# A two-layer Fourier convolution on one core: in the first pass, a quarter of the subtractions that split x into two float16 parts move from VectorE to GpSimd

## The chip, the cores and the metric

The kernel runs on one core of a Trainium2 chip (trn2). The metric is the device time of one execution in microseconds, the median of several executions. Engine names are those of the profile: PE is TensorE (PEld its weight loads), DVE is VectorE, ACT is ScalarE, POOL is GpSimd, SP is SyncE, which here only issues DMAs.

## The reference

x has shape 8 x 256 x 256 x 64 (image, height, width, channel) in float32. Two layers follow one another; each normalizes x in 32 groups of two channels, takes a 2-D Fourier transform, keeps the lowest modes (16 x 16 in layer 0, 32 x 32 in layer 1), multiplies them by complex weights across channels, transforms back, adds a linear map of the channels, and adds the result to x:

```python
x = x + _L0_conv_ref(_gn(x), L0_conv_conv, L0_conv_skip_kernel, L0_conv_skip_bias)
x = x + _L1_conv_ref(_gn(x), L1_conv_fw1, L1_conv_fw2, L1_conv_W, L1_conv_b)
```

Only the start of this work bears on the change: the truncated Fourier transform of x over height, and the sums of products of channels from which the group statistics come.

## The kernel before, in words

The kernel has four stages: pass_1 reads x once and makes for each image its low Fourier modes and the 64 x 64 sums of products of channels ("gram"); norm_0 and mix_project work on the modes alone; pass_2 reads x again and writes the output. The change lies in pass_1.

pass_1 goes over 8 images, each in 8 **steps** of 16 columns (CW) of each half of the width. A step has four **pieces** i = 0 to 3 (two halves of the height hh, two halves of the width blk), each a tile of 128 partitions x 1024 values (16 columns x 64 channels). Numbers of pieces and steps below count from 0. For each piece:

- SP loads it as float32 into `stage[t % 2][i]` once the tile's last user is through, that is when the low part of the piece two steps back is made (L133 to L140; the wait is on `low`).
- ACT rounds it to float16, the **high part** (`split` of ACT, L151), and counts up `high`. Piece 0 also waits until PE is done with the parts buffer two steps back (`parts_used`).
- DVE subtracts that from the float32 value and stores the float16 rest, the **low part** (`split` of DVE, L237), and counts up `low`.

PE then makes, for each of two column halves of the step, `row_products` (L314, 12 matmuls, 6 for hh = 0 and 6 for hh = 1) and `gram_products` (L330, 32 matmuls). In the first column half the six matmuls of hh = 0 wait for the low parts of pieces 0 and 1, and the six of hh = 1 for those of pieces 2 and 3:

```python
pe.wait_ge(low, (b * STEPS + t) * QUADS + 2 * (hh + 1) + 2 * QUADS)
```

ACT and DVE also empty PE's results: `take_rows` (ACT for the first column half, L158; DVE for the second, L245), and, from the second image on, work for the image before: in steps 0 to 3 PE transposes its rows (`turn`, L343) and ACT (L166) and DVE (L253) take two turns each per step; in steps 4 and 5 PE makes `columns` (L356); step 6 has nothing more; in step 7 PE makes `turn_columns` (L365), and ACT and DVE take the modes (L177, L269), which ACT's queue stores (L184).

The order on every engine is written out by hand in that engine's `image`. While PE works on step t, ACT and DVE make the parts of step t+1. ACT's order in a step t is: piece 0 of the step ahead, take_rows, take_turn, pieces 1, 2 and 3, take_turn. DVE's is: piece 0, take_turn, pieces 1, 2 and 3, take_rows, take_turn. So nothing of a step's pieces 1 to 3 is split before ACT has taken the rows of the step that PE is in. POOL has no work in pass_1.

The functions `images` loop over the images in pairs, so that after images 2, 4 and 6 the program of PE, ACT and DVE goes back or out of a loop.

Of the kernel before, what the change touches and what calls it, by code (L numbers as in the profile page):

```python
# [27 lines left out]
ALU = mybir.AluOpType  # L28
# [4 lines left out]
C = 64  # L33
# [6 lines left out]

CW = 16
QUADS = 4
ROW_W = 8
TURN_C = 4
COLUMN_K = 8
# [39 lines left out]
def pass_1(nc, B, x, modes_x, gram, rows_dft, cols_dft, eye):  # L85

    with Memory(nc) as m:
        stage = [[m.sb(f"stage{s}_{i}", [P, CW, C]) for i in range(QUADS)] for s in range(2)]
        parts = [m.sb(f"parts{s}", [P, QUADS, CW, 2 * C], F16) for s in range(2)]
        rows = [m.sb(f"rows{i}", [P, C, P]) for i in range(2)]  # L90
        turned = m.sb("rows_turned", [P, P, C])
        columns_out = [m.sb(f"columns_out{i}", [P, COLUMN_K, C]) for i in range(2)]
        modes = m.sb("modes", [P, K1 // 2, 2 * K1])
        row_ps = [m.ps(f"row_ps{i}", [P, ROW_W, C]) for i in range(2)]
        gram_ps = m.ps("gram_ps", [P, 512])
        turn_ps = [m.ps(f"turn_ps{i}", [P, TURN_C, P]) for i in range(2)]
        column_ps = [m.ps(f"column_ps{i}", [P, COLUMN_K, C]) for i in range(2)]

        landed = [[m.sem(f"stage_landed{s}_{i}") for i in range(QUADS)] for s in range(2)]
        high = m.sem("parts_high")  # L100
        low = m.sem("parts_low")
        parts_used = m.sem("parts_used")
        gram_taken = m.sem("gram_taken")
        rows_ready = m.sem("rows_ready")
# [9 lines left out]
        block = m.stack.enter_context(nc.Block())  # L114
        STEPS = P // CW
# [3 lines left out]
        def modes_of(i):  # L119

            return modes[:, :, :].rearrange("p (j i a) y -> p i a j y", i=2, a=COLUMN_K // 2)[:, i]
# [8 lines left out]
        @block.sync  # L130
        def _(sp):
            with sp.Fori(0, B) as b:
                for t in range(STEPS):  # L133
                    for i in range(QUADS):
                        hh, blk = divmod(i, 2)
                        sp.wait_ge(low, (b * STEPS + t) * QUADS + i + 1)
                        sp.dma_start(
                            stage[t % 2][i][:, :, :],
                            x[bass.ds(b, 1), hh * P:(hh + 1) * P, blk * P + t * CW:blk * P + (t + 1) * CW, :]
                            .rearrange("o h w c -> h (o w) c")).then_inc(landed[t % 2][i], 16)  # L140

        def next_step(b, t):
            return (b, t + 1) if t + 1 < STEPS else (b + 1, 0)

        @block.scalar
        def _(act):
            def split(b, t, i):
                act.wait_ge(landed[t % 2][i], 16 * (b * (STEPS // 2) + t // 2 + 1))
                if i == 0:
                    act.wait_ge(parts_used, b * STEPS + t + 1)  # L150
                nc.scalar.activation(parts[t % 2][:, i, :, 0:C], stage[t % 2][i][:, :, :], ACT.Copy).then_inc(high, 1)  # L151

            def take_rows(b, parity, t, lag):
                act.wait_ge(rows_ready, 2 * (b * STEPS + t) + 1)
                if t == 0 and lag:
                    act.wait_ge(turn_ready, b * 2 * TURN_STEPS)
                j = t * CW
                nc.scalar.activation(rows[parity][:, :, j:j + ROW_W], row_ps[0][:, :, :].rearrange("p w c -> p c w"),  # L158
                                     ACT.Copy).then_inc(rows_taken[0], 1)
# [50 lines left out]
            act.sem_inc(modes_stored, 1)  # L210
            for i in range(QUADS):
                split(0, 0, i)
# [7 lines left out]

        @block.vector
        def _(dve):
            dve.sem_inc(low, 2 * QUADS)
            dve.sem_inc(gram_taken, 1)
            dve.sem_inc(modes_taken, 2)
            for i in range(2):
                dve.sem_inc(rows_taken[i], 1)
                dve.sem_inc(turn_taken[i], 1)
            dve.sem_inc(parts_used, 2)
            dve.sem_inc(columns_ready, 1)  # L230
            for i in range(2):
                dve.sem_inc(columns_taken[i], 1)

            def split(b, t, i):
                dve.wait_ge(high, (b * STEPS + t) * QUADS + i + 1)
                v = parts[t % 2]
                nc.vector.tensor_tensor(v[:, i, :, C:2 * C], stage[t % 2][i][:, :, :], v[:, i, :, 0:C],  # L237
                                        ALU.subtract).then_inc(low, 1)

            def take_rows(b, parity, t, lag):  # L240
                dve.wait_ge(rows_ready, 2 * (b * STEPS + t) + 2)
                if t == 0 and lag:
                    dve.wait_ge(turn_ready, b * 2 * TURN_STEPS)
                j = t * CW + ROW_W
                nc.vector.tensor_copy(rows[parity][:, :, j:j + ROW_W],  # L245
                                      row_ps[1][:, :, :].rearrange("p w c -> p c w")).then_inc(rows_taken[1], 1)

            def take_turn(b, s):
                dve.wait_ge(turn_ready, ((b + 1) * TURN_STEPS + s) * 2 + 2)
                if s == 0:  # L250
                    dve.wait_ge(columns_ready, 2 * b + 1)
                c = s * 2 * TURN_C + TURN_C
                nc.vector.tensor_copy(turned[:, :, c:c + TURN_C],  # L253
                                      turn_ps[1][:, :, :].rearrange("p c n -> p n c")).then_inc(turn_taken[1], 1)

            def take_gram(b):
                dve.wait_ge(parts_used, (b + 1) * STEPS + 2)
                nc.vector.tensor_copy(gram[:, bass.ds(b, 1), :].rearrange("p o c -> p (o c)"),
                                      gram_ps[:, 0:2 * C]).then_inc(gram_taken, 1)

            def take_columns(b):
                dve.wait_ge(columns_ready, 2 * b + 3)
                nc.vector.tensor_scalar(columns_out[1][:, :, :], column_ps[1][:, :, :], 1 / 256, None,
                                        ALU.mult).then_inc(columns_taken[1], 1)

            def take_modes(b):
                dve.wait_ge(modes_ready, 2 * b + 2)
                dve.wait_ge(modes_stored, 32 * b + 1)
                nc.vector.tensor_copy(modes_of(1), turn_ps[1][:, :, :].rearrange("p a (j y) -> p a j y", j=2)  # L269
                                      ).then_inc(modes_taken, 1)  # L270

            def image(b, parity, lag, last):
                for t in range(STEPS):
                    ahead = not (last and t + 1 == STEPS)
                    nb, nt = next_step(b, t)
                    if lag and t == 0:
                        take_gram(b - 1)
                    if ahead:
                        split(nb, nt, 0)
                    if lag and 2 * t < TURN_STEPS:  # L280
                        take_turn(b - 1, 2 * t)
                    if ahead:
                        split(nb, nt, 1)
                        split(nb, nt, 2)
                        split(nb, nt, 3)
                    take_rows(b, parity, t, lag)
                    if lag and 2 * t + 1 < TURN_STEPS:
                        take_turn(b - 1, 2 * t + 1)
                    if lag and t == 6:
                        take_columns(b - 1)  # L290
                if lag:
                    take_modes(b - 1)

            for i in range(QUADS):
                split(0, 0, i)
            images(dve, image)
            take_gram(B - 1)
            for s in range(TURN_STEPS):
                take_turn(B - 1, s)
            take_columns(B - 1)  # L300
            take_modes(B - 1)

        @block.tensor
        def _(pe):
            def row_products(b, t, half):
                pe.wait_ge(rows_taken[half], b * STEPS + t + 1)
                v = parts[t % 2]
                n = 0
                for hh in range(HALVES):
                    if half == 0:  # L310
                        pe.wait_ge(low, (b * STEPS + t) * QUADS + 2 * (hh + 1) + 2 * QUADS)
                    for p, q in ((0, 0), (0, 1), (1, 0)):
                        for blk in range(2):
                            last = nc.tensor.matmul(  # L314
                                row_ps[half][blk * C:(blk + 1) * C, :, :], rows_dft[:, hh, q, :],
                                v[:, 2 * hh + blk, half * ROW_W:(half + 1) * ROW_W, p * C:(p + 1) * C],
                                start=(n == 0), stop=(n == 5))
                        n += 1
                last.then_inc(rows_ready, 1)

            def gram_products(b, t, half):
                if t == 0 and half == 0:
                    pe.wait_ge(gram_taken, b + 1)
                for w in range(half * ROW_W, (half + 1) * ROW_W):
                    for hh in range(HALVES):
# [1236 lines left out]
```

## Time and profile before

| | us |
|---|---|
| median of 3 executions | 2086.52 |
| lowest and highest | 2084.43, 2096.21 |
| the profiled execution, its own time | 2084.49 |
| its span, first to last instruction | 2082.7 |
| of it pass_1, from 12 to 523 | 511 |

Busy time in the span: PE 1814.6 us (87%), DVE 1430.7 (69%), ACT 1147.3 (55%), POOL 282.2 (14%). The page has a line per group of instructions (mean duration and the idle time ahead of them with what ended it), a timeline gives start, duration, engine, line, output and inputs of each, merging equal neighbours ("x3"), and a bracket at the end says how long the engine had been idle and whose signal ended that.

### The profile page before, as it was taken

Reading aid. Unit: us, or ns where it says so; the run is one execution under the profiler, and the core shown is the slowest. Engines: PE = TensorE matmul, PEld = TensorE weight load, DVE = VectorE, ACT = ScalarE, POOL = GpSimd, SP = SyncE. Lnnn points to the kernel's source line nnn. Section 1 sums busy time; section 2 is a strip of 40 time slices with the busy share of each in tenths; the row PEclk is TensorE's granted clock in tenths of the full one; section 3 lists DMA queues with packets and bytes.
Section 4 is the critical chain, followed back from the end, with each engine's and each line's share of the span. In section 5 each row is a group of like instructions: output and inputs, shape, how many; then the busy total and the mean of one; then the engine's idle time right before and its main releaser. Section 6 shows DMA issues by size and latency. Waiting matters only on the chain.

```text
span 2082.7 us, 56521 instructions
## 1 busy us (share of the span) xinstructions
PE 1814.6 (87%) x23854; PEld 1395.4 (67%) x23854; DVE 1430.7 (69%) x2159; ACT 1147.3 (55%) x1877; POOL 282.2 (14%) x526
## 2 busy tenths in 40 slices
PE   5898998898199398788379999999999999999999
PEld 3555555555047376676367878878788787887887
DVE  5886887875346522232567888878788787887887
ACT  5765676664043211112356667766677666776665
POOL 0000000000001200000405014040130402304000
PEclk9999999999555599999689999999999999999999
DMA  8887887882975799995459888798887888878886
GB/s 307 310 297 260 284 292 263 288 293 91 195 92 87 199 246 261 271 242 160 152 161 329 309 285 295 306 329 315 289 294 295 319 315 296 296 291 319 307 320 242
DMA packets 210168, 546.79 MB, mean 263 GB/s; under 512 B 64323, under 2 KB 139587, under 8 KB 173635
## 3 DMA queue, kind: packets, MB, share of 16 engines
q1 hardware_dynamic: 150866, 458.18, 65.3%
q10 hardware_dynamic: 53680, 41.95, 7.8%
q0 software_dynamic: 5376, 43.07, 7.0%
q8 instruction: 193, 3.16, 0.6%
q14 instruction: 53, 0.43, 0.1%
HBM read 361.68 MB, written 148.96 MB: 245 GB/s over the span
## 4 chain that ended last, share of the span: by engine, by line
PE 43%; DMA 7%; DVE 1%; POOL 0%; issue 0%; ACT 0%; DVEq 0%; POOLq 0%
PE ps_y L1439 14%; PE ps_xt L1386 9%; PE ps_wave L1425 9%; DMA x_in<-in_x 7%; PE ps_col L1406 5%; PE ps_y L1429 5%; DVE by_channel L803 1%; DMA tile<-high_tile 0%; DVE low_tile L1329 0%; DMA planes_in<-planes 0%; POOL tile L1256 0%; PE ps_wave L1406 0%; POOL planes_in L1244 0%; DVE by_channel L804 0%; DVE y_out L1358 0%
## 5 line engine op out<-in xcount | busy, mean ns | idle before, releaser
L1288 ACT ACTIVATE x_turned<-ps_xt 128x512 f16<-128x512 f32 x512 | 305.6, 597 | 319.4 <-PE ps_xt L1386 319.4
L1439 PE MATMUL ps_y<-apply,x_turned 128*128 128x128 f16 x6144 | 427.2, 219 | 0.0
L1439 PEld LDWEIGHTS ps_y<-apply,x_turned 128*128 128x128 f16 x6144 | 376.6, 98 | 64.2
L1337 DVE TENSOR_TENSOR x_turned<-ps_xt,x_turned 128x512 f16<-128x512 f32 x512 | 351.6, 687 | 94.5 <-ACT x_turned L1288 94.5
L1358 DVE SCALAR_TENSOR_TENSOR y_out<-ps_y,relu 128x512 f32<-128x512 f32 x512 | 351.6, 687 | 19.9 <-PE ps_y L1439 1.1
L237 DVE TENSOR_TENSOR parts<-stage,parts 128x1024 f16<-128x1024 f32 x256 | 302.0, 1221 | 89.2 <-ACT parts L151 88.7
L1386 PE MATMUL ps_xt<-c_eye,x_in 128*128 128x128 f32 x2048 | 310.8, 274 | 11.1 <-DMA x_in<-in_x 11.1
L1298 ACT ACTIVATE relu<-ps_wave 128x512 f32<-128x512 f32 x512 | 303.4, 593 | 14.5 <-PE ps_wave L1425 14.5
L151 ACT ACTIVATE parts<-stage 128x1024 f16<-128x1024 f32 x256 | 254.4, 1049 | 45.5 <-issue 25.2
L314 PE MATMUL row_ps<-parts,c_rows_dft 128*64 128x512 f16 x1536 | 202.7, 390 | 71.4 <-DVE parts L237 62.0
L1329 DVE SCALAR_TENSOR_TENSOR low_tile<-ps_col,high_tile 128x512 f16<-128x512 f32 x248 | 171.1, 691 | 92.1 <-ACT high_tile L1281 92.1
L1386 PEld LDWEIGHTS ps_xt<-c_eye,x_in 128*128 128x128 f32 x2048 | 215.4, 141 | 12.4 <-DMA x_in<-in_x 12.3
L1425 PE MATMUL ps_wave<-high_tile,c_waves_h 128*128 128x512 f16 x512 | 194.3, 379 | 13.5 <-DMA tile<-high_tile 13.5
L1425 PE MATMUL ps_wave<-low_tile,c_waves_h 128*128 128x512 f16 x512 | 194.3, 379 | 0.0
L1429 PE MATMUL ps_y<-tile,c_waves_h 128*128 128x512 f16 x512 | 194.3, 379 | 0.0
L314 PEld LDWEIGHTS row_ps<-parts,c_rows_dft 128*64 128x64 f16 x1536 | 76.4, 111 | 168.0 <-DVE parts L237 66.7
L1406 PEld LDWEIGHTS ps_col<-c_waves_w,by_channel 128*128 128x128 f16 x1984 | 133.1, 99 | 80.1 <-DVE by_channel L805 22.1
L1406 PE MATMUL ps_col<-c_waves_w,by_channel 128*128 128x128 f16 x1984 | 153.0, 221 | 22.4 <-DVE by_channel L805 21.7
L803 POOL COPY by_channel<-planes_in 128x256 f16<-128x256 f16 x232 | 147.2, 858 | 148.7 <-DMA planes_in<-planes 148.7
L330 PEld LDWEIGHTS gram_ps<-parts 128*64 128x64 f16 x4096 | 130.9, 111 | 34.7 <-issue 5.7
L1281 ACT ACTIVATE high_tile<-ps_col 128x512 f16<-128x512 f32 x248 | 147.9, 597 | 6.5 <-PE ps_col L1406 4.5
L330 PE MATMUL gram_ps<-parts 128*64 128x128 f16 x4096 | 138.3, 221 | 5.5 <-issue 3.3
(133 smaller groups left out, 1743.6 us busy)
## 6 DMA issues: line engine op xcount, KB each, us to landing
stage<-in_x SPq DMA_DIRECT2D x256, 512.0 KB, 5.0
x_in<-in_x SPq DMA_DIRECT2D x128, 1024.0 KB, 10.9
out_y<-y_out SPq DMA_DIRECT2D x128, 1024.0 KB, 6.9
fw_first<-in_fw SPq DMA_DIRECT2D x9, 2048.0 KB, 16.5
fw<-in_fw ACTq DMA_DIRECT2D x8, 2048.0 KB, 20.0
fw<-in_fw SPq DMA_DIRECT2D x8, 2048.0 KB, 18.0
fw_first<-in_fw ACTq DMA_DIRECT2D x7, 2048.0 KB, 20.6
tile<-high_tile POOLq DMA_DIRECT2D x48, 240.0 KB, 13.6
```

What stands on the lines that cost most here:

```text
L237: nc.vector.tensor_tensor(v[:, i, :, C:2 * C], stage[t % 2][i][:, :, :], v[:, i, :, 0:C], ALU.subtract).then_inc(low, 1)
L314: last = nc.tensor.matmul(row_ps[half][blk * C:(blk + 1) * C, :, :], rows_dft[:, hh, q, :], v[:, 2 * hh + blk, half * ROW_W:(half + 1) * R ...
L330: last = nc.tensor.matmul(gram_ps[blk * C:(blk + 1) * C, 0:2 * C], col[:, 0:C], col, start=first, stop=final)
L1288: nc.scalar.activation(turned[u % 2][:, 0, :, :], ps_turn[u % 2][:, :, :], ACT.Copy).then_inc(turn_high, 1)
L1298: nc.scalar.activation(relu[u % 2][:, :, :], ps_wave[u % 2][:, :, :].rearrange("p c w -> p w c"), ACT.Relu, scale=1 / 16).then_inc(relu_re ...
L1337: nc.vector.tensor_tensor(v[:, 1, :, :], ps_turn[u % 2][:, :, :], v[:, 0, :, :], ALU.subtract).then_inc(turn_split, 1)
L1358: nc.vector.scalar_tensor_tensor(out=y_out[ch % Y_SLOTS][:, j * UW:(j + 1) * UW, :], in0=ps_y[u % 2][:, :, :].rearrange("p c w -> p w c"), ...
L1386: last = nc.tensor.transpose(ps_turn[u % 2][:, k, :], x_in[ch % X_SLOTS][:, at:at + 2, :] .rearrange("p w c -> p (w c)"), w["eye"][:, :])
L1406: last = nc.tensor.matmul(column_bank(b, t, g)[:, :, c, :], by_channel[:, g * GC + c, :], w["waves_w"][:, q, t * WB:(t + 1) * WB], start=( ...
L1425: mm = nc.tensor.matmul(ps_wave[u % 2][:, :, :], w["waves_h1"][:, hh, q, :], v, start=(q == 0), stop=(q == 1))
L1429: nc.tensor.matmul(ps_y[u % 2][:, :, :], w["waves_h0"][:, hh, :], zero, start=True, stop=False)
L1439: mm = nc.tensor.matmul(ps_y[u % 2][:, :, 2 * k:2 * k + 2], turned[u % 2][:, p, k, :], apply[:, bass.ds(b, 1), q, :, :].rearrange("p o c w ...
```

## The change

The low part of piece 3 of every step is made by POOL, with a semaphore `low_pool`; DVE keeps pieces 0, 1 and 2 and `low` counts three per step. SP's wait ahead of the reload of `stage[...][3]`, and PE's wait ahead of the six matmuls of hh = 1, follow suit: the latter is now for DVE's third piece and for POOL's.

```diff
+DVE_QUADS = 3
...
+        low_pool = m.sem("parts_low_pool")
...
-                        sp.wait_ge(low, (b * STEPS + t) * QUADS + i + 1)
+                        if i < DVE_QUADS:
+                            sp.wait_ge(low, (b * STEPS + t) * DVE_QUADS + i + 1)
+                        else:
+                            sp.wait_ge(low_pool, b * STEPS + t + 1)
...
-            dve.sem_inc(low, 2 * QUADS)
+            dve.sem_inc(low, 2 * DVE_QUADS)
+            dve.sem_inc(low_pool, 2)
...
                     if ahead:
                         split(nb, nt, 1)
                         split(nb, nt, 2)
-                        split(nb, nt, 3)
...
-            for i in range(QUADS):
+            for i in range(DVE_QUADS):
                 split(0, 0, i)
...
+        @block.gpsimd
+        def _(pool):
+            def split(b, t):
+                pool.wait_ge(high, (b * STEPS + t) * QUADS + QUADS)
+                v = parts[t % 2]
+                nc.gpsimd.tensor_tensor(v[:, DVE_QUADS, :, C:2 * C], stage[t % 2][DVE_QUADS][:, :, :],
+                                        v[:, DVE_QUADS, :, 0:C], ALU.subtract).then_inc(low_pool, 1)
+
+            with pool.Fori(0, B) as b:
+                for t in range(STEPS):
+                    split(b, t)
...
                     if half == 0:
-                        pe.wait_ge(low, (b * STEPS + t) * QUADS + 2 * (hh + 1) + 2 * QUADS)
+                        pe.wait_ge(low, (b * STEPS + t) * DVE_QUADS + min(2 * (hh + 1), DVE_QUADS) + 2 * DVE_QUADS)
+                        if hh == 1:
+                            pe.wait_ge(low_pool, b * STEPS + t + 3)
```

On DVE, a step with turns (steps 0 to 3 of the second and later images). Before, three subtractions of pieces 1 to 3 stand between two takings of turned rows and rows:

```order
L253 COPY rows_turned<-turn_ps 128x128x4 [waits turn_ready]
L235 REGISTER_ALU
L237 TENSOR_TENSOR parts<-stage_1,parts 128x16x64 [waits parts_high]
L235 REGISTER_ALU
L237 TENSOR_TENSOR parts<-stage_2,parts 128x16x64 [waits parts_high]
L235 REGISTER_ALU
L237 TENSOR_TENSOR parts<-stage_3,parts 128x16x64 [waits parts_high]
L245 COPY rows<-row_ps 128x64x8 [waits rows_ready]
```

and now:

```order
L259 COPY rows_turned<-turn_ps 128x128x4 [waits turn_ready]
L241 REGISTER_ALU
L243 TENSOR_TENSOR parts<-stage_1,parts 128x16x64 [waits parts_high]
L241 REGISTER_ALU
L243 TENSOR_TENSOR parts<-stage_2,parts 128x16x64 [waits parts_high]
L251 COPY rows<-row_ps 128x64x8 [waits rows_ready]
```

The instruction on `stage_3` is gone from DVE, and its take_rows follows piece 2 directly. On POOL, at the head of the program's pass_1, where nothing stood, there is now a loop of such pairs:

```order
L313 TENSOR_TENSOR parts<-stage_3,parts 128x16x64 [waits parts_high]
L311 ISA
L313 TENSOR_TENSOR parts<-stage_3,parts 128x16x64 [waits parts_high]
L311 ISA
L313 TENSOR_TENSOR parts<-stage_3,parts 128x16x64 [waits parts_high]
```

Each is released by the high part of piece 3. On PE the wait ahead of the second six matmuls of a step's first column half, before:

```order
L314 MATMUL row_ps<-parts,c_rows_dft 64x512 [waits parts_low,rows_taken_act]
L314 MATMUL row_ps<-parts,c_rows_dft 64x512 x5
L314 MATMUL row_ps<-parts,c_rows_dft 64x512 [waits parts_low]
L314 MATMUL row_ps<-parts,c_rows_dft 64x512 x5
L330 MATMUL gram_ps<-parts 64x128 x32
```

and now:

```order
L333 MATMUL row_ps<-parts,c_rows_dft 64x512 [waits parts_low,rows_taken_act]
L333 MATMUL row_ps<-parts,c_rows_dft 64x512 x5
L333 MATMUL row_ps<-parts,c_rows_dft 64x512 [waits parts_low_pool,parts_low]
L333 MATMUL row_ps<-parts,c_rows_dft 64x512 x5
L349 MATMUL gram_ps<-parts 64x128 x32
```

The order of PE's work is the same; its second wait has two semaphores.

## Rows read from the trace of the kernel before

**Rows 1.** The page: busy time of each engine

```profile
PE 1814.6 (87%) x23854; PEld 1395.4 (67%) x23854; DVE 1430.7 (69%) x2159; ACT 1147.3 (55%) x1877; POOL 282.2 (14%) x526
```

**Rows 2.** Windows: stretch, length, busy PE, PEld, DVE, ACT, POOL, then PE's granted clock, DMA share, GB/s

```profile
12.00:28.00 16.00, 7.28 (x94) 4.43 (x94) 8.81 (x8) 10.40 (x11) 0.00 (x0) 1.00 0.96 362
...
12.00:523.00 511.00, 439.12 (x6464) 282.92 (x6464) 389.84 (x408) 327.07 (x401) 0.00 (x0) 0.99 0.80 272
```

**Rows 3.** Waits in 100 to 500: us in total, times, longest

```profile
PE row_ps L314 <- DVE parts L237: 29.2, 35, 1.4
```

**Rows 4.** Timeline of a step with turns (start us, us, engine, line, what)

```profile
271.95 0.84 PE L314 MATMUL row_ps<-parts,c_rows_dft 128*64 128x512 f16 x6 [0.62 <-DVE parts L237]
...
272.83 0.60 ACT L158 ACTIVATE rows<-row_ps 128x512 f32<-128x512 f32 x1 [1.13 <-PE row_ps L314]
...
274.31 0.60 ACT L166 ACTIVATE rows_turned<-turn_ps 128x512 f32<-128x512 f32 x1 [0.88 <-PE turn_ps L343]
...
274.80 2.94 ACT L151 ACTIVATE parts<-stage 128x1024 f16<-128x1024 f32 x3
275.88 3.50 DVE L237 TENSOR_TENSOR parts<-stage,parts 128x1024 f16<-128x1024 f32 x3 [0.44 <-ACT parts L151]
...
279.43 0.84 PE L314 MATMUL row_ps<-parts,c_rows_dft 128*64 128x512 f16 x6 [0.62 <-DVE parts L237]
...
280.49 1.21 DVE L237 TENSOR_TENSOR parts<-stage,parts 128x1024 f16<-128x1024 f32 x1
```

**Rows 5.** Timeline of a step of the first image, without turns

```profile
28.87 0.84 PE L314 MATMUL row_ps<-parts,c_rows_dft 128*64 128x512 f16 x6 [0.72 <-DVE parts L237]
...
30.24 3.89 ACT L151 ACTIVATE parts<-stage 128x1024 f16<-128x1024 f32 x4
...
31.33 3.50 DVE L237 TENSOR_TENSOR parts<-stage,parts 128x1024 f16<-128x1024 f32 x3 [0.78 <-ACT parts L151]
...
34.88 0.84 PE L314 MATMUL row_ps<-parts,c_rows_dft 128*64 128x512 f16 x6 [1.34 <-DVE parts L237]
```

**Rows 6.** norm_0: POOL's own subtraction L535 (ns min/median/max), DVE beside it (timeline)

```profile
L535 POOL TENSOR_TENSOR plane_parts<-planes,plane_parts x6: 1144/1406/4352, 662.0 to 679.9; 128x512 f16<-128x512 f32 x6
...
662.04 4.28 POOL L535 TENSOR_TENSOR plane_parts<-planes,plane_parts 128x512 f16<-128x512 f32 x1 [133.26 <-ACT planes L569]
...
664.90 0.41 DVE L677 TENSOR_TENSOR x_modes<-x_modes,x 64x256 f32<-64x256 f32 x1
665.35 1.26 DVE L682 SCALAR_TENSOR_TENSOR x<-x_modes,x 64x256 f32<-64x256 f32 x1
...
L682 DVE SCALAR_TENSOR_TENSOR x<-x_modes,x x16: 407/408/1367, 665.3 to 674.1; 64x256 f32<-64x256 f32 x16
...
674.54 4.42 DVE L686 TENSOR_TENSOR x<-x 64x4096 f32<-64x4096 f32 x1
...
679.94 1.14 POOL L535 TENSOR_TENSOR plane_parts<-planes,plane_parts 128x512 f16<-128x512 f32 x1
```

**Rows 7.** Timeline: a step with columns (piece 3 of step 5), then step 7

```profile
289.37 3.50 DVE L237 TENSOR_TENSOR parts<-stage,parts 128x1024 f16<-128x1024 f32 x3 [0.18 <-ACT parts L151]
...
294.10 1.46 PE L314 MATMUL row_ps<-parts,c_rows_dft 128*64 128x512 f16 x12
...
308.55 0.84 PE L314 MATMUL row_ps<-parts,c_rows_dft 128*64 128x512 f16 x6 [1.44 <-DVE parts L237]
```

**Rows 8.** Timeline: from one image to the next, without and with a loop's end

```profile
251.65 3.50 DVE L237 TENSOR_TENSOR parts<-stage,parts 128x1024 f16<-128x1024 f32 x3 [0.18 <-ACT parts L151]
...
256.51 1.28 ACTq L184 DMA_DIRECT2D modes_x<-modes  x2
...
264.47 0.84 PE L314 MATMUL row_ps<-parts,c_rows_dft 128*64 128x512 f16 x6 [1.43 <-DVE parts L237]
...
318.63 2.77 PE L314 MATMUL row_ps<-parts,c_rows_dft 128*64 128x512 f16 x12 [4.87 <-issue]
```

**Rows 9.** The page's DMA issues: count, KB each, us to landing

```profile
stage<-in_x SPq DMA_DIRECT2D x256, 512.0 KB, 5.0
```

## The prediction

> **What bounds the kernel now.** Read the page's busy shares first. PE is busy 87% of the span, DVE 69%, POOL 14%, none of that in pass_1 [rows 1]. Then the windows: pass_1 takes 511 us, in which PE is busy 439 and DVE 390, PE's granted clock is 0.99 (its upper level, 2.4 GHz), and POOL does nothing [rows 2]. So DVE is not full, PE nearly is, and POOL is free. Shares don't say which wait ends a step, so the waits come next: between 100 and 500 us PE stood 29.2 us for DVE's low parts, 35 times [rows 3]. That is all that a faster splitting could give back there. Then the timeline of one step, which shows what lies ahead of such a wait.
>
> In a step with turns [rows 4], call the start of PE's second six matmuls zero (271.95). ACT takes the rows at 0.88 and the turned rows at 2.36, and rounds pieces 1, 2 and 3 from 2.85 to 5.79 (274.80 + 2.94). DVE's three subtractions begin at 3.93 and end at 7.43; the reader is to see that three take 3.50 us, so they follow one another every 1.14 us, and pieces 1 and 2 alone would end 2.36 us after their start, at 6.29. PE's next second six begins at 7.48, 0.05 us behind DVE, after 0.62 us of waiting. So the step is a ring: PE's rows, ACT's rounding, the low part of piece 3, PE. **The low part of piece 3 is a link of this ring**, and it is the link that the change moves. In a step of the first image [rows 5] the ring is the same without the turns: 6.01 us, ACT rounding from 1.37, DVE from 2.45 to 5.95, PE waiting 1.34 us.
>
> **What POOL's subtraction costs.** The trace has one like it: POOL's L535 in norm_0, float32 minus float16 into float16, as here, but on 512 values per partition where a piece has 1024. It takes 1.144 us at least, 1.406 in the median and 4.352 at most [rows 6]. The long ones are to be understood. One starts at 662.04 and lasts 4.28 us, to 666.32, while DVE does subtraction after subtraction of two SBUF tiles, the last from 664.90 to 665.31: POOL ends 1.01 us after DVE's last. DVE's next instruction, which normally takes 0.408 us, takes 1.26. The same once more: DVE's 4.42 us operation ends at 678.96, and POOL's next instruction starts at 679.94, so the blocked one was through 0.98 us after DVE. So the two engines exclude one another while both work on two SBUF inputs, and POOL needs about 1.01 us for 512 values from the moment it gets in. For 1024 I take twice that, **h = 2.02 us**. The ends for h: 2 x 1.406 = 2.81 above (the median, with whatever disturbs it, doubled), and 1.01 below (all of it a cost per instruction); 2 x 1.144 = 2.29 also counts its start-up twice, which here passes while POOL is kept out anyway. 2.02 is nearest to what was seen of a blocked one.
>
> The Trainium skill (SBUF — State Buffer, "SBUF: two separate sides") calls this an exclusive lock between a DVE operation with two SBUF inputs and a GpSimd one that reads SBUF, in which "the other fully blocks". The trace agrees. The rule speaks against this change, since it puts POOL's work behind piece 2; without it the sum would be the one of the second rival below.
>
> The Trainium skill (GPSIMD Engine Reference, "Elementwise — side-by-side cycle accounting") gives 4497 ns for such an operation on 2048 values against 2293 on DVE; an estimate from it is 2.25 us for a piece, by which the sum would come out near 2130. No row here has that size.
>
> **The change part by part.**
> *Step with turns.* POOL is released at 5.79, finds DVE in piece 2, gets in at 6.29 and ends at 6.29 + h; PE starts 0.05 later. The period becomes 6.34 + h in place of 7.48: **h - 1.14 more, 0.88 us**. PE's wait there grows from 0.62 to 1.50 us. It repeats for steps 2, 3 and 4 of seven images: 21 times.
> *First image.* Pieces 1 and 2 end at 2.45 + 2.36 = 4.81, POOL at 6.83, PE at 6.88 in place of 6.01: 0.87 us, in all 8 steps and the next image's step 0 (the same ring): 9 times.
> *Step 7.* PE waits 1.44 us for DVE [rows 7], the ring is whole again: 0.88 us, 7 times.
> *Steps 5 and 6, with columns.* PE has more work. Piece 3 of step 5 is made on DVE by 292.87, and PE wants it after six matmuls of the group that starts at 294.10, some 0.65 later (the pitch of six in these rows). POOL would be through at 289.37 + 2.36 + 2.02 = 293.75. It is hidden; the cover is 1.0 us, so it holds up to h = 3.0.
> *From one image to the next.* Steps 0 and 1 would pay 0.88 each. But DVE, which has one subtraction less, takes the modes 1.14 us sooner, so ACT's storing DMAs (at 256.51) and the rounding that waits behind them come sooner too [rows 8]. Before, DVE ended piece 3 of step 0 at 251.65 + 3.50 = 255.15, and PE's zero lay at 255.20; step 1's wait ended at 264.47, 1.8 us later than the ring would have it (255.20 + 7.48). Now step 0 lies 0.88 later at 256.08 and step 1 at 256.08 + 6.34 + 2.02 = 264.44, about where it was: the two cost 2 x 0.88 - 1.8, **nothing**, at four borders (into images 2, 4, 6 and 7). With h above 2.02 each 0.1 us costs 0.2. At the borders where the loop turns (into 3 and 5) PE stands 4.87 us for its own program [rows 8], which hides step 0; step 1 pays 0.88 once, into image 5; into 3 PE was not waiting. Into image 1 step 1 pays 0.88. So twice.
> *SP and the loads.* SP's wait for piece 3, with piece 0's reload behind it, ends 0.88 us later relative to the ring. A load lands in 5.0 us [rows 9] and its tile is read two steps on, some 15 us later: no cost. DVE's piece 0, which began at 8.54 (280.49), can now begin at 7.5, is held until POOL is through at 8.31 and ends sooner than before; in the first image it is held until 6.83 and ends near 8.1, while DVE's next piece comes at 6.88 + 2.45. Neither is waited for. ACT's work is unchanged.
> *After pass_1* nothing is touched; all stages meet at its end, so what pass_1 loses the kernel loses.
>
> **Sum:** 21 + 9 + 7 + 2 = 39 times 0.88 is 34 us, plus 0 at four borders. Against the profiled execution's own time, 2084.49, that is 2119; the median of the runs shown is 2086.52, 2.0 higher, so I say 2120.
>
> **Rivals.**
> 1. *POOL is longer*, h = 2.81: 39 x 1.67 + 4 x 1.5 = 71, 2156. For it: the median row, if what lies above 1.144 in it is not from DVE's work beside it. Against: the two that were kept out needed 1.01 and at most 1.0 us once they were in. 14%.
> 2. *No exclusion for these shapes*: POOL starts at 5.87 with DVE still in piece 2 and ends 2.29 later, at 8.16. The period grows by 0.73, the sum is 39 x 0.73 = 28, 2113. For it: only that L535's partners were other tiles and shapes. 10%.
> 3. *Not slower, or faster*: most of POOL's time is a cost per instruction, and 1024 values take hardly more than 512. It decides at h = 1.14, where POOL is level with DVE's third piece on the ring; with h = 1.01, 39 x 0.13 = 5 us are gained and about 1 us at each of four borders, by the earlier modes: 2076. Between (h = 1.6) it is 2100. Against: POOL held DVE up for 0.85 us (1.26 less 0.41) over 512 values, and the held part should grow with them. 8%, of it 4% below h = 1.3.
> 4. *POOL is kept out beyond piece 2*, as it was at 662.04 through a row of DVE subtractions, and comes only after the next piece 0. That would run from 7.5 to 8.7 on the ring, POOL to 10.7, PE's start at 10.8 in place of 7.48: 3.3 us more, and by the same working 2.6 in the first image; 30 x 3.3 + 9 x 2.6 = 122 us, 2207. Against: take_rows and take_turn, which read PSUM, lie between piece 2 and piece 0. 3%.
> 5. *PE's clock falls* (to its lower level, 1.2 GHz) in the first image, where it would be busy 6.01 - 1.34 = 4.67 of 6.88 us. After a stand of 4.87 us twelve matmuls took 2.77 us [rows 8] against 1.46 in a step [rows 7]; 4.67 would become 8.9, 2.0 more in 8 steps: 16 us on top, 2135. Against: from 12 to 28 us it is busy 7.28 of 16.00 and the granted clock is 1.00 [rows 2]. 3%.
>
> **How the numbers follow.** The forecast (h from 1.85 to 2.5 with the exclusion) has 62%. The range is 2102 to 2155: from a little above h = 1.6, over rival 2, to h = 2.8; what lies outside is the rest of rivals 1, 3 and 4, some 15%. A measurement of this kernel can tell about 0.5%, 10 us, from no change. Faster by more than that needs h below about 0.95 or a gain I don't see: 2%. Within 10 us of before (up to 2097) needs h below 1.5: 5%. Slower: 93%.
>
> **What the changed profile would show.** POOL's subtraction x64, some 2.4 us each, since it is released before piece 2 ends; it ends 2.0 us after DVE's piece 2. PE's wait ahead of the second six 1.5 us in steps with turns and 2.2 in the first image, put down to POOL; periods of 8.4 and 6.9 us; steps with columns as before. DVE's instruction count down by 64, its other times the same except piece 0 in the first image, stretched by 1.4 us. pass_1 545 us. I would be wrong if POOL ends before DVE would have, if the loads start to be waited for, or if the step's end is set by something other than the low part of piece 3.

## The result and the profile after

| | before | changed |
|---|---|---|
| median, executions taken with the result | 2091.36 us (4) | 2137.39 us (4) |
| lowest and highest | 2084.43, 2096.50 | 2132.10, 2137.74 |
| profiled execution: its time, its span | 2084.49, 2082.7 | 2137.4, 2135.4 |
| start of norm_0 (its first load), from the span's start | 526.25 | 569.02 |
| SP's first load of mix_project | 696.69 | 740.23 |
| pass_2's first load | 1007.72 | 1060.52 |

The ratio is 1.0216, with a 95% interval of 1.0175 to 1.0258: **2.2% slower**, 46 us by the medians. The two profiled executions lie 53 us apart: 42.8 us arise in pass_1 (569.02 - 526.25), norm_0 is the same within 1 us, and 9 us appear in mix_project, which the change does not touch (see e8).

The windows of the changed kernel (the columns are those of [rows 2]):

```profile
12.00:80.00 68.00, 45.84 (x710) 32.17 (x710) 43.04 (x37) 42.03 (x46) 21.25 (x9) 0.92 0.92 325
...
12.00:569.02 557.02, 453.70 (x6464) 298.36 (x6464) 349.32 (x344) 327.69 (x401) 154.06 (x64) 0.96 0.76 250
```

POOL is now busy 154 us of pass_1 with 64 subtractions, and DVE 40.5 us less than in [rows 2], though it gave up 64 subtractions of 1.14 us each, 73 us: the rest is its own standing behind POOL, which counts as busy. PE's busy time has grown from 439 to 454 us with the same matmuls, and its granted clock is 0.96 over pass_1, 0.92 in its first 68 us. The trace's answer on the line of POOL's subtraction in the changed kernel (count, ns min/median/max, first and last start):

```profile
L313 POOL TENSOR_TENSOR parts<-stage,parts x64: 2116/2411/2428, 21.7 to 531.8; 128x1024 f16<-128x1024 f32 x64
```

and on DVE's:

```profile
L243 DVE TENSOR_TENSOR parts<-stage,parts x192: 1215/1225/2547, 16.4 to 531.0; 128x1024 f16<-128x1024 f32 x192
```

POOL takes 2.41 us where DVE takes 1.22; the maximum of DVE's has doubled. The timeline of a step with turns, to be laid beside [rows 4]:

```profile
291.21 2.94 ACT L156 ACTIVATE parts<-stage 128x1024 f16<-128x1024 f32 x3
...
292.29 2.36 DVE L243 TENSOR_TENSOR parts<-stage,parts 128x1024 f16<-128x1024 f32 x2 [0.45 <-ACT parts L156]
...
294.22 2.41 POOL L313 TENSOR_TENSOR parts<-stage,parts 128x1024 f16<-128x1024 f32 x1 [5.92 <-ACT parts L156]
...
295.77 1.95 DVE L243 TENSOR_TENSOR parts<-stage,parts 128x1024 f16<-128x1024 f32 x1
296.69 0.84 PE L333 MATMUL row_ps<-parts,c_rows_dft 128*64 128x512 f16 x6 [1.48 <-POOL parts L313]
...
305.02 0.84 PE L333 MATMUL row_ps<-parts,c_rows_dft 128*64 128x512 f16 x6 [1.48 <-POOL parts L313]
```

DVE's piece 2 ends at 294.65. POOL was released at 294.22 and ends at 296.63, 1.98 us after DVE. DVE's next piece 0 starts at 295.77 and ends at 297.72, 1.09 us after POOL: it was held off in turn. PE's start follows POOL's end by 0.06 us, and the period is 8.33 us (before 7.48), PE's wait 1.48 (before 0.62).

The first image shows something more. Two steps of it in the changed kernel:

```profile
38.47 0.84 PE L333 MATMUL row_ps<-parts,c_rows_dft 128*64 128x512 f16 x6 [2.27 <-POOL parts L313]
...
40.50 2.66 PE L333 MATMUL row_ps<-parts,c_rows_dft 128*64 128x512 f16 x12
...
45.42 0.84 PE L333 MATMUL row_ps<-parts,c_rows_dft 128*64 128x512 f16 x6 [0.71 <-POOL parts L313]
```

After a stand of 2.27 us twelve matmuls take 2.66 us where 1.46 is usual [rows 7]: PE runs at its lower level for a while. The next step's wait shrinks to 0.71 us in exchange, and the period is 6.95 us.

### The profile page after: what moved, and what is told of

Read it like the earlier page. It is cut to its first block, busy times and chain, and to the rows that moved or that the text cites. A ratio compares the mean times of both kernels' runs of the same rounds, so it can differ in the third digit from the quotient of the medians.

```text
span 2135.4 us, 56597 instructions
## 1 busy us (share of the span) xinstructions
PE 1835.2 (86%) x23854; PEld 1415.2 (66%) x23854; DVE 1387.2 (65%) x2095; ACT 1147.7 (54%) x1877; POOL 437.0 (20%) x590
## 4 chain that ended last, share of the span: by engine, by line
PE 42%; DMA 7%; DVE 1%; POOL 0%; issue 0%; ACT 0%; DVEq 0%; POOLq 0%
PE ps_y L1458 14%; PE ps_xt L1405 9%; PE ps_wave L1444 9%; DMA x_in<-in_x 6%; PE ps_col L1425 5%; PE ps_y L1448 4%; DVE by_channel L822 1%; DMA tile<-high_tile 0%; DVE low_tile L1348 0%; DMA planes_in<-planes 0%; POOL tile L1275 0%; PE ps_wave L1425 0%; POOL planes_in L1263 0%; DVE by_channel L823 0%; DVE y_out L1377 0%
## 5 line engine op out<-in xcount | busy, mean ns | idle before, releaser
L243 DVE TENSOR_TENSOR parts<-stage,parts 128x1024 f16<-128x1024 f32 x192 | 259.2, 1377 | 135.0 <-ACT parts L156 134.7
L333 PE MATMUL row_ps<-parts,c_rows_dft 128*64 128x512 f16 x1536 | 208.9, 399 | 103.4 <-POOL parts L313 75.3
L313 POOL TENSOR_TENSOR parts<-stage,parts 128x1024 f16<-128x1024 f32 x64 | 154.1, 2407 | 379.7 <-ACT parts L156 379.7
L333 PEld LDWEIGHTS row_ps<-parts,c_rows_dft 128*64 128x64 f16 x1536 | 81.4, 113 | 200.5 <-issue 92.2
L349 PEld LDWEIGHTS gram_ps<-parts 128*64 128x64 f16 x4096 | 139.5, 115 | 29.3 <-issue 5.6
```

What stands on the lines that cost most here:

```text
L333: last = nc.tensor.matmul(row_ps[half][blk * C:(blk + 1) * C, :, :], rows_dft[:, hh, q, :], v[:, 2 * hh + blk, half * ROW_W:(half + 1) * R ...
```

## The experiments

All times are taken beside runs of the kernel before on the same chip, e1 to e4 on one and e5 to e8 on another. Since the stages behind pass_1 scatter (see e8), the sharper measure is the end of pass_1, read from the profile as the time of norm_0's first load: 526.2 us before, 569.0 in the changed kernel.

### e1: piece 0 on POOL instead of piece 3

```diff
-                pool.wait_ge(high, (b * STEPS + t) * QUADS + QUADS)
+                pool.wait_ge(high, (b * STEPS + t) * QUADS + 1)
...
-                nc.gpsimd.tensor_tensor(v[:, DVE_QUADS, :, C:2 * C], stage[t % 2][DVE_QUADS][:, :, :],
-                                        v[:, DVE_QUADS, :, 0:C], ALU.subtract).then_inc(low_pool, 1)
+                nc.gpsimd.tensor_tensor(v[:, 0, :, C:2 * C], stage[t % 2][0][:, :, :],
+                                        v[:, 0, :, 0:C], ALU.subtract).then_inc(low_pool, 1)
```

DVE makes pieces 1, 2 and 3 in their old places; SP's and PE's waits follow.

> POOL makes the low part of piece 0 of every step instead of piece 3; DVE keeps 1, 2 and 3. Theory A (the ring: POOL costs only because piece 3 is the last link): piece 0 is not on the ring, so steps with turns are 7.48 us again, the first image's 6.01, and pass_1 ends near 526 us as before (the kernel with piece 3 on POOL: 569); the time within 5 us of before. Theory B (POOL's work as such slows the pass, by holding DVE off the shared way into SBUF, whichever piece it has): pass_1 ends some 20 to 43 us later than before, since 64 instructions of 2 us each still exclude DVE's.

Measured: 2090.43 us (2084.37 to 2098.64) against 2089.20 before, ratio 1.0014 (0.9995 to 1.0034). pass_1 ends at 524.3 us. The line of POOL's subtraction in e1:

```profile
L312 POOL TENSOR_TENSOR parts<-stage,parts x64: 2116/2134/2685, 16.7 to 484.3; 128x1024 f16<-128x1024 f32 x64
```

and the timeline of a step with turns:

```profile
270.12 0.84 PE L332 MATMUL row_ps<-parts,c_rows_dft 128*64 128x512 f16 x6 [0.63 <-DVE parts L243]
...
277.61 0.84 PE L332 MATMUL row_ps<-parts,c_rows_dft 128*64 128x512 f16 x6 [0.62 <-DVE parts L243]
```

The same 64 subtractions, 2.13 us each, on the same engine, cost nothing: the period is 7.49 us and PE waits for DVE again. Theory A holds. What the change costs is not POOL's work but its place, the last link of the ring.

### e2: half of piece 3 on POOL

```diff
-                nc.gpsimd.tensor_tensor(v[:, DVE_QUADS, :, C:2 * C], stage[t % 2][DVE_QUADS][:, :, :],
-                                        v[:, DVE_QUADS, :, 0:C], ALU.subtract).then_inc(low_pool, 1)
+                nc.gpsimd.tensor_tensor(v[:, DVE_QUADS, 0:ROW_W, C:2 * C], stage[t % 2][DVE_QUADS][:, 0:ROW_W, :],
+                                        v[:, DVE_QUADS, 0:ROW_W, 0:C], ALU.subtract).then_inc(low_pool, 1)
...
+            for i in range(2):
+                nc.gpsimd.memset(parts[i][:, DVE_QUADS, ROW_W:CW, C:2 * C], 0.0).then_inc(cleared, 1)
+            pool.wait_ge(cleared, 2)
```

> POOL subtracts only the first 8 of the 16 columns of piece 3, 512 values instead of 1024; the low part of the other 8 columns is left zero (one clearing ahead of the loop). Theory A (POOL's held time grows with the values: 2.0 us for 1024, 1.0 for 512): POOL ends 1.0 us after DVE's piece 2, 0.14 sooner than DVE's own piece 3 would, so a step with turns takes 7.35 us, and pass_1 ends some 5 us sooner than before, near 521. Rival (most of POOL's 2.4 us is a cost per instruction): the step stays at 7.9 us or more, and pass_1 ends 15 us or more later than before.

Measured: pass_1 ends at 516.95 us, 9.3 sooner than before, so POOL at half the size is faster than DVE's whole piece. The line of POOL's subtraction in e2:

```profile
L314 POOL TENSOR_TENSOR parts<-stage,parts x64: 1147/1441/1447, 21.0 to 482.3; 128x512 f16<-128x512 f32 x64
```

and the timeline of a step with turns:

```profile
265.80 0.84 PE L338 MATMUL row_ps<-parts,c_rows_dft 128*64 128x512 f16 x6 [0.51 <-POOL parts L314]
...
273.15 0.84 PE L338 MATMUL row_ps<-parts,c_rows_dft 128*64 128x512 f16 x6 [0.50 <-POOL parts L314]
```

The period is 7.35 us as forecast. With the ring's 6.34 us up to DVE's piece 2, POOL's held time is 1.01 us for 512 values and 8.33 - 6.34 = 1.99 for 1024: proportional. The other 4 us lie mainly at the borders between images, where DVE's modes come sooner (step 7 to step 1 takes 14.2 us, 121.61 to 135.80, against 15.45 before). The total time was 2086.99 us (2080.16 to 2099.84) against 2089.20, ratio 0.9998 (0.9976 to 1.0021): the 9 us don't show in it. The profiled execution had 1565.4 us behind pass_1, the two of before 1556.5 and 1563.2. Whether that is scatter alone was not settled.

### e3: POOL behind DVE's piece 2

```diff
                 pool.wait_ge(high, (b * STEPS + t) * QUADS + QUADS)
+                pool.wait_ge(low, (b * STEPS + t) * DVE_QUADS + DVE_QUADS + 2 * DVE_QUADS)
```

> POOL's subtraction waits, besides the high part of piece 3, for DVE's low part of piece 2. Theory A (DVE's piece 2 keeps POOL out anyway): the same step, 8.33 us plus at most 0.1, POOL's instructions some 2.1 us each instead of 2.41, pass_1 within 5 us of the changed kernel's 569. Rival (the two overlap and POOL is simply 2.4 us long): POOL's instructions stay 2.4 us and the step grows by 0.4 us to 8.75, 39 times, so pass_1 ends near 585.

Measured: 2147.79 us (2138.90 to 2153.26), ratio 1.0266 (1.0234 to 1.0298); pass_1 ends at 579.8 us. The line of POOL's subtraction in e3:

```profile
L314 POOL TENSOR_TENSOR parts<-stage,parts x64: 2112/2124/2138, 21.1 to 544.5; 128x1024 f16<-128x1024 f32 x64
```

and the timeline of a step with turns:

```profile
303.64 0.84 PE L334 MATMUL row_ps<-parts,c_rows_dft 128*64 128x512 f16 x6 [1.69 <-POOL parts L314]
...
312.19 0.84 PE L334 MATMUL row_ps<-parts,c_rows_dft 128*64 128x512 f16 x6 [1.69 <-POOL parts L314]
```

Undisturbed, POOL takes 2.12 us, and 2.41 in the changed kernel: the 0.29 more was standing. So the two do exclude one another, and theory A is right in kind. Its number was too low: the period is 8.55 us, 0.22 above the changed kernel's, where 0.1 was allowed and the rival said 0.4. The 0.22 is the hand-over (POOL starts 0.08 us behind the end of DVE's piece 2, 301.47 and 301.39) and the first 0.13 us of POOL's instruction (2.12 less 1.99), which in the changed kernel pass while DVE still holds it off. 39 times 0.22 is 8.6 of the 10.8 us that pass_1 got longer, where theory A allowed 5. By the end of pass_1 alone e3 lies nearer its rival (585); it is POOL's duration, 2.12 where the rival said 2.4, that decides.

### e4: PE kept busy in its wait

```diff
                         if hh == 1:
+                            for _ in range(fillers):
+                                nc.tensor.matmul(spare_ps[0:C, :], rows_dft[:, 0, 0, :],
+                                                 v[:, 0, 0:ROW_W, 0:C], start=True, stop=True)
                             pe.wait_ge(low_pool, b * STEPS + t + 3)
...
-                        row_products(b, t, half)
+                        row_products(b, t, half, 5 if not lag else (2, 5, 5, 5, 5, 0, 0, 5)[t])
```

> The changed kernel, with up to 5 matmuls of 512 columns (some 1.1 us, operands ready, result unused, in the one free PSUM bank) put on PE ahead of its wait for piece 3, in the steps where it waits 1.5 us and more. Theory A (beyond 39 rings of 0.85 us, the rest of the 43 us that pass_1 lost came from PE's granted clock falling in the longer stands): the clock of pass_1 goes from 0.96 back to 0.98 or more, and pass_1 ends 5 to 9 us sooner than the changed kernel's 569. Rival (the rest is the ring's own, POOL slower at places or the borders between images): the clock rises and pass_1 ends within 2 us of 569, or later.

Measured: 2121.95 us (2118.21 to 2124.01), ratio 1.0150 (1.0125 to 1.0175), where the changed kernel has 1.0216; pass_1 ends at 555.5 us, **13.6 us sooner** than in the changed kernel, with 229 more matmuls recorded (6693 for 6464). The windows of e4:

```profile
12.00:80.00 68.00, 52.55 (x791) 31.28 (x792) 49.05 (x37) 42.19 (x47) 21.38 (x9) 1.00 0.94 334
...
12.00:555.46 543.46, 488.27 (x6693) 305.67 (x6693) 354.43 (x344) 327.26 (x401) 154.14 (x64) 0.99 0.77 256
```

and its timeline of a step with turns:

```profile
289.76 0.84 PE L337 MATMUL row_ps<-parts,c_rows_dft 128*64 128x512 f16 x6 [0.40 <-POOL parts L314]
...
298.10 0.84 PE L337 MATMUL row_ps<-parts,c_rows_dft 128*64 128x512 f16 x6 [0.40 <-POOL parts L314]
```

The period of a step with turns is the same 8.34 us, so the ring is untouched; the clock is back at 1.00 in the first 68 us and 0.99 over pass_1. Theory A holds in kind and was too low in size (5 to 9 us). So the 42.8 us of pass_1 split into 29.2 (555.46 - 526.25) that stay when PE is kept busy, and 13.6 that the filling gives back. Not all of the 13.6 is the clock: 1.2 us stand between the two profiles already at the second six of the first step (23.94 and 22.76), where ACT had waited longer for a load (1.55 us against 0.23). Some 12 us are left for the clock. This rests on one profile of each kernel; the medians differ by 15 us the same way.

The Trainium skill (TensorE: Matmul & The Clock Gate, "Part 1: The HAM clock gate (the "warmup" mystery)") has a block that sets TensorE's clock by how busy it has recently been. The trace agrees in so far as the clock fell behind stands of 2.27 us, and stayed up when they were filled. But the length of the stand does not decide alone. In e3 PE stood longer, 2.50 us in each of five steps of the first image one after another, and its clock was 1.00 through the first four of them, from 28 to 68 us; it fell only behind the fifth. The same stretch of the changed kernel, then of e3:

```profile
28.00:68.00 40.00, 31.26 (x511) 22.36 (x509) 27.96 (x24) 24.78 (x29) 14.46 (x6) 0.90 0.92 319
...
28.00:68.00 40.00, 26.16 (x503) 19.08 (x499) 31.39 (x23) 23.43 (x28) 12.73 (x6) 1.00 0.92 313
```

What else decides was not tried.

### e5, e6, e7: a shorter ring, without POOL, with piece 3 on POOL, with piece 0 on POOL

If the ring is what sets the step, it can be shortened: ACT stands idle ahead of take_rows, so it can round piece 1 there as well, and only pieces 2 and 3 lie behind take_rows. The edit of the kernel before (e5), the same on the changed kernel (e6), and on e1's with DVE's piece 0 absent (e7):

```diff
                     if ahead:
                         split(nb, nt, 0)
+                        split(nb, nt, 1)
                     take_rows(b, parity, t, lag)
...
                     if ahead:
-                        split(nb, nt, 1)
                         split(nb, nt, 2)
```

on ACT, and on DVE

```diff
                     if ahead:
                         split(nb, nt, 0)
+                        split(nb, nt, 1)
                     if lag and 2 * t < TURN_STEPS:
                         take_turn(b - 1, 2 * t)
                     if ahead:
-                        split(nb, nt, 1)
                         split(nb, nt, 2)
```

> The kernel before (no POOL work), in which ACT rounds piece 1 of the step ahead too before it takes the rows, and DVE subtracts it before its first take_turn. Theory A (the ring from ACT's take_rows over pieces 1 to 3 to PE's wait sets the step): with only pieces 2 and 3 behind take_rows the ring is 1.14 us shorter, below PE's own 6.86 us in a step with turns, so those take 6.86 (before 7.48), PE's wait in step 7 falls from 1.44 to about 0.3, and the first image's steps from 6.01 to 5.2 or to what the loads allow; pass_1 ends between 493 and 503 instead of 526, and the time falls by 1.1 to 1.6%. Rival (the loads or DVE's total work set the pace and the ring only looks like it): steps with turns stay above 7.3 us, pass_1 ends above 518.

> The same order on ACT and DVE in the changed kernel (piece 3 on POOL). Theory A: the ring is 5.20 + 1.99 = 7.2 us in a step with turns (8.33 in the changed kernel), so PE waits 0.3 to 0.4 us there, and pass_1 ends 10 to 20 us later than with the same order and no POOL work (e5). Rival (once DVE's queue is shorter, POOL's subtraction is covered): 6.86 us, and pass_1 ends within 3 us of e5.

> The same order, with piece 0 on POOL. In steps with turns both theories say PE's own 6.86 us, as in e5. In the first image DVE has four subtractions and a copy, 5.2 us, against PE's 4.67. Theory A (DVE's total work then sets the first image's step): here it is 4.9 us or less, and e5's 5.2. Rival (the loads set it, 2 MB per step at some 370 GB/s, 5.7 us): the same 5.6 to 5.9 us in both, and POOL's help is worth nothing anywhere; pass_1 ends within 2 us of e5.

| | POOL has | median us (range) | ratio to before (95%) | pass_1 ends | step with turns | step of the first image |
|---|---|---|---|---|---|---|
| e5 | nothing | 2056.50 (2053.09 to 2061.57) | 0.9845 (0.9816 to 0.9874) | 489.8 | 6.67 | 5.14 |
| e6 | piece 3 | 2083.48 (2077.93 to 2089.69) | 0.9970 (0.9952 to 0.9989) | 515.8 | 7.20 | 5.81 |
| e7 | piece 0 | 2065.45 (2059.69 to 2067.41) | 0.9881 (0.9854 to 0.9909) | 501.5 | 6.69 to 6.76 | 5.35 |

The timeline of e5: in the steps with turns PE goes from group to group without a wait.

```profile
247.21 1.49 PE L314 MATMUL row_ps<-parts,c_rows_dft 128*64 128x512 f16 x12
...
253.88 1.49 PE L314 MATMUL row_ps<-parts,c_rows_dft 128*64 128x512 f16 x12
```

The timeline of e6, two steps with turns:

```profile
267.05 0.84 PE L333 MATMUL row_ps<-parts,c_rows_dft 128*64 128x512 f16 x6 [0.35 <-POOL parts L313]
...
274.25 0.84 PE L333 MATMUL row_ps<-parts,c_rows_dft 128*64 128x512 f16 x6 [0.34 <-POOL parts L313]
```

The timeline of e7, a step of the first image, where POOL has piece 0 and DVE pieces 1, 2 and 3:

```profile
51.08 2.14 POOL L313 TENSOR_TENSOR parts<-stage,parts 128x1024 f16<-128x1024 f32 x1 [3.21 <-ACT parts L156]
...
51.98 4.59 DVE L243 TENSOR_TENSOR parts<-stage,parts 128x1024 f16<-128x1024 f32 x3 [0.16 <-ACT parts L156]
...
56.62 0.84 PE L333 MATMUL row_ps<-parts,c_rows_dft 128*64 128x512 f16 x6 [0.78 <-DVE parts L243]
```

**e5 is faster than both kernels**, by 1.55% against before. Its step is PE's own work, 6.67 us (I had 6.86, the sum of busy times, whose neighbours overlap a little), and pass_1 ends 36.4 us sooner, 3 us below my range (35.1 against the profile of e8, taken on the same chip). e6 confirms the ring once more, 7.20 us where it was put at 7.2, and costs 26.0 us more than e5, where I had 10 to 20. e7 refuted both of its theories: in the first image neither DVE's total work (4.9 us) nor the loads (5.6 to 5.9) set the step. It is 5.35 us, *longer* than e5's 5.14 although DVE has a quarter less to subtract. DVE's three subtractions take 4.59 us in place of 3.50, because the first stands until POOL is done. Three of DVE's at 1.14 and one of POOL's at 1.99 in a row make 5.41; four of DVE's and its copy make 5.16. That is what happens where DVE sets the step: a subtraction moved to POOL takes 1.99 us out of a time that both share, and frees 1.14. By the medians e7 is 9 us slower than e5, and its pass_1 ends 11.7 us later: 2.3 us of that have built up by the end of the first image (67.33 and 64.99), and most of the rest lies at the borders between images (10.09 us from step 0 to step 1 of image 2, where e5 takes 9.23) and in two steps in which the clock was low (8.16 us each). Those were not looked into.

### e8: the kernel before once more

> The kernel before once more, for a second profile. Theory A (pass_1 is the same each time and the time's scatter comes from mix_project and pass_2): pass_1 ends at 526 us within 1, steps with turns 7.48 us, while the stretch from mix_project's first load to pass_2's first, 311 us in the first profile, may come out some 5 us longer. Rival (the clock's changes make pass_1 vary by itself): pass_1's end differs by more than 3 us.

Measured: 2090.0 us. pass_1 ends at 524.96, 1.3 us from the first profile (theory A had 1 us, its rival over 3), with the same 7.48 us in its timeline:

```profile
269.99 0.84 PE L314 MATMUL row_ps<-parts,c_rows_dft 128*64 128x512 f16 x6 [0.63 <-DVE parts L237]
...
277.47 0.84 PE L314 MATMUL row_ps<-parts,c_rows_dft 128*64 128x512 f16 x6 [0.62 <-DVE parts L237]
```

From mix_project's first load to pass_2's it is 314.6 us against 311.0, and behind that 1077.1 against 1075.0. So one profile of before stands 6.8 us above the other in stages that are the same, and the one shown ahead of the prediction was a short one. In the other profiles mix_project takes 313.7 (e7) to 321.8 us (e3); what makes it vary was not looked into.

## Why the prediction was right, and where its sizes were off

The direction, the mechanism and the range (2102 to 2155) held; the point was 17 us low: 9 us in pass_1, 5 in the time of before that it started from, and the rest behind pass_1. That rival 5's 2135 comes within 3 us of the measured 2137 is in part luck, as the term on the clock below shows.

- *The ring.* "h - 1.14 more, 0.88 us" in a step with turns: measured 0.85 (8.33 for 7.48), with h = 1.99 for 2.02. POOL's end 2.0 us behind DVE's piece 2, its 2.4 us per instruction and PE's wait of 1.5 us came out as written. Its list of signs had DVE's other times unchanged; in a step with turns DVE's piece 0 reads 1.95 us for 1.21, since it stands behind POOL as the working said. e1 shows that the place in the ring is the cause.
- *h in proportion to the values*, against the ends 1.01 and 2.81: e2 and the changed kernel give 1.01 and 1.99. Rivals 1 and 3 fall. The estimate from the Trainium skill (GPSIMD Engine Reference, "Elementwise — side-by-side cycle accounting"), 2.25 us, stands against 2.12 undisturbed, of which 1.99 count. Rival 2 (no exclusion) falls by e3 and by DVE's held-off piece 0. Rival 4 (POOL kept out beyond piece 2) did not happen.
- *Steps 5 and 6, the loads* cost nothing, as said: in the changed kernel PE has no wait of the kind there, and ACT waits for a load only in the first steps (4.1 us in all).
- *The borders.* Four were to cost nothing. Compared with e4, where the clock is 0.99 over pass_1 as before, step 7 to step 1 takes 15.26 us into image 2 (134.09 to 149.35), before 15.45: right, even slightly less. At the two where the loop turns it was less than forecast: from step 7 to step 2 before took 30.35 us into image 3 and 29.06 into image 5, and e4 takes 30.18 and 28.91, where I had 0.88 and 1.76 more. A part of the gain into image 3 is the clock there, 0.60 before (192.73 to 205.14) and 0.83 in e4 (208.05 to 218.68).
- *The sum.* 34 us were forecast for pass_1; with the clock kept up it is 29.2. Of the 5 us between them 3 lie at the two borders where the loop turns and 1.2 in the ring (39 times 0.03).
- **The term that was mis-sized is the clock.** Rival 5 had 3%, in the first image alone, with 16 us on top. It happened: e4 puts some 12 us on it. But it lay elsewhere than I had it. The first image's ring hides the slower matmuls, since PE has slack there (6.95 us a step for 6.85 in e4), and most was paid behind it. The changed kernel lies 2.0 us behind e4 at the end of the first image (80.19 and 78.19), 1.2 of them from the start; 9.1 at step 4 of image 6 (446.34 and 437.24), 12.0 at the last step 7 (534.38 and 522.41). The growth sits at the borders: 1.6 us into image 1, 2.4 into image 2, 1.0 and 2.2 into 3 and 5, where the loop turns, and 2.6 into 7. There PE stands 2.28 us in step 7 (into image 1 in step 0), where a stand in the steps with turns is 1.48, and behind no stand of 1.48 did the clock fall. Behind the same 2.28 us in images 3 and 5 it did not fall either, and nothing was lost into images 4 and 6; e3's first image, above, is of the same kind. What makes the difference stays open. My evidence against the rival, a clock of 1.00 from 12 to 28 us with PE busy less than half, was weak twice over. It was of the start of the pass, and not of steps with stands of 2.27 us over and over. And PE was not at full speed in that stretch: its first two groups of six took 1.49 us each, where 0.84 is usual in [rows 4] and [rows 5]:

```profile
22.21 1.49 PE L314 MATMUL row_ps<-parts,c_rows_dft 128*64 128x512 f16 x6 [1.87 <-DVE parts L237]
```

- *The total.* 42.8 us in pass_1, and 46 by the medians. The prediction's sum started from the profiled 2084.49 us and added 2.0 for the median; the median taken with the result is 2091.36, 5 us more.

## What to carry to other kernels

Before work is moved to an idle engine, find the ring that sets the step and see whether the work is a link of it: the same 64 subtractions cost 29 us as its last link, 43 with what the clock did, and nothing on a piece that is not in it, and neither place gained anything. That holds while the ring is what sets the step: once it was shortened, piece 0 on POOL cost 11.7 us too (e7 against e5). If two engines exclude one another on this kind of operation, moving work between them does not relieve the busier one, it only makes the shared time longer (1.99 us for 1.14). The gain lay in shortening the ring by reordering: rounding one piece ahead of the wait for PE's rows gave 1.55% with two moved lines on two engines.

## What the runs showed of the hardware that I had not expected

A wait of PE can cost more than its own length. Stands of 2.27 us, every second step of the first image, went with a granted clock of 0.92 from 12 to 80 us, while stands of 1.34 us in the kernel before left it at 1.00; five matmuls without use in each stand ended pass_1 13.6 us sooner, some 12 of them by the clock. The length of a stand alone does not foretell it: in e3 four stands of 2.50 us in a row left the clock at 1.00. And the duration of a blocked instruction includes its standing, on either engine: POOL's 2.12 us reads 2.41, DVE's 1.22 up to 2.55, with nothing in the waits to say so.
